# Depthwise sign convolution, NHWC: image loads of 128 rows instead of 112

**Profiler page.** The page is one execution under the profiler, slowest core; times in us unless marked ns, Lnnn a source line. Parts: engine busy times, 40 slices in busy tenths (PEclk is TensorE's granted clock), DMA queues, the critical chain, the costliest instruction groups (busy, mean ns, idle before and its releaser), DMA issues.

```text
span 1509.9 us, 32179 instructions
## 1 busy us (share of the span) xinstructions
PE 828.4 (55%) x12800; PEld 797.3 (53%) x12800; DVE 867.1 (57%) x1062; ACT 530.1 (35%) x1281; POOL 4.2 (0%) x18
## 2 busy tenths in 40 slices
PE   0794466536565644764455656447653656464570
PEld 0784366536465544664455646447653556463570
DVE  6894466436664645664656636556643666264670
ACT  0562334413343323343233424224441334243340
POOL 1000000000000000000000000000000000000000
PEclk9996778757876777786678858777866787577885
DMA  9999999999999999999999999999999999999999
GB/s 224 237 264 277 279 264 282 280 282 283 270 291 278 274 275 282 277 290 272 276 279 270 291 273 290 284 268 282 285 282 274 281 264 279 268 271 276 282 268 250
DMA packets 807521, 414.20 MB, mean 274 GB/s; under 512 B 4236, under 2 KB 807052, under 8 KB 807388
## 3 DMA queue, kind: packets, MB, share of 16 engines
q1 hardware_dynamic: 807388, 412.09, 110.4%
HBM read 206.55 MB, written 205.52 MB: 273 GB/s over the span
## 4 chain that ended last, share of the span: by engine, by line
DMA 55%; SPq 32%; PE 5%; issue 3%; DVE 2%; ACT 0%; DVEq 0%; ACTq 0%
DMA out_dram<-slots 52%; SPq L102 20%; SPq L106 12%; PE conv L231 4%; DMA slots<-x_dram 4%; DVE slots L291 1%; DVE signs L280 1%; SPq L132 1%; ACT unread L183 0%; PE averages L209 0%; DVE bands L249 0%; SPq L140 0%; DVEq L43 0%; SPq L111 0%; ACT stats L175 0%
## 5 line engine op out<-in xcount | busy, mean ns | idle before, releaser
L231 PE MATMUL conv<-signs,bands 112*128 112x112 fp8e4 x12288 | 792.8, 228 | 63.7 <-issue 36.9
L231 PEld LDWEIGHTS conv<-signs,bands 112*128 112x128 fp8e4 x12288 | 749.2, 106 | 87.5 <-issue 76.3
L183 ACT ACTIVATE unread<-slots 112x896 uint8<-112x896 f32 x512 | 481.7, 942 | 576.0 <-DMA slots<-x_dram 576.0
L280 DVE TENSOR_SCALAR signs<-slots,stats 112x896 fp8e4<-112x896 f32 x512 | 348.6, 681 | 493.1 <-ACT stats L175 492.8
L291 DVE TENSOR_TENSOR slots<-slots,conv 112x896 f32<-112x896 f32 x512 | 554.0, 1082 | 97.5 <-PE conv L231 96.8
L209 PE MATMUL averages<-stats,averager 112*112 112x2 f32 x512 | 92.5, 250 | 576.4 <-ACT unread L183 542.1
L209 PEld LDWEIGHTS averages<-stats,averager 112*112 112x112 f32 x512 | 81.7, 204 | 583.5 <-ACT unread L183 510.1
L175 ACT COPY stats<-averages 112x2 f32<-112x2 f32 x256 | 41.0, 160 | 356.1 <-PE averages L209 356.1
L183 ACT ACTIVATION_READ_ACCUMULATOR unread<-slots 112x1 f32 x512 | 95.8, 187 | 0.0
L273 DVE TENSOR_TENSOR bands<-mask,pattern 112x672 uint32<-112x672 uint32 x32 | 25.9, 850 | 0.0
L252 DVE TENSOR_SCALAR bands<-bands 112x6144 f32<-112x6144 f32 x1 | 3.4, 3360 | 10.7 <-DMA bands<-kern_dram 10.7
(11 more groups left out here) (5 smaller groups left out, 0.5 us busy)
## 6 DMA issues: line engine op xcount, KB each, us to landing
slots<-x_dram SPq DMA_DIRECT2D x128, 1568.0 KB, 14.3
out_dram<-slots SPq DMA_DIRECT2D x128, 1568.0 KB, 14.3
bands<-kern_dram SPq DMA_DIRECT2D x6, 126.0 KB
bands<-kern_dram SPq DMA_DIRECT2D x2, 84.0 KB
bands<-kern_dram SPq DMA_DIRECT2D x2, 42.0 KB
```

Source lines behind the costliest of these rows:

```text
L183: nc.scalar.activation(unread[:, g % 2, :, :], slots[:, slot, :, g * GC:(g + 1) * GC], ACT.Copy, accum_out=stats[:, slot, g:g + 1]).then_i ...
L231: product = nc.tensor.matmul(sums_to[:, c, 0:W], bands[:, at:at + FULL], signs[:, g % SIGN_BUFS, c // QC, dw:dw + W, c % QC], start=dw == ...
L280: nc.vector.tensor_scalar(signs[:, g % SIGN_BUFS, :, 1:W + 1, :], slots[:, slot, :, g * GC:(g + 1) * GC].rearrange("p w (q c) -> p q w c", ...
```

**Timings so far.**

| what | value |
|---|---|
| median of 3 runs | 1506.51 us (1504.19 to 1522.09) |
| the profiled execution, its own time | 1511.64 us |
| its span in the profile | 1509.9 us |
| busy: TensorE, VectorE, ScalarE | 828.4, 867.1, 530.1 us |
| data moved by DMA | 414.20 MB, mean 274 GB/s |
| packets of the kernel's own DMA queue | 807388 |

**Computes.**

```python
def _gn(v, G=32, eps=1e-5):                      # 32 groups of 8 channels
    B_, H_, W_, C_ = v.shape
    g = v.reshape(B_, H_, W_, G, C_ // G)
    m = jnp.mean(g, axis=(1, 2, 4), keepdims=True)
    s = jnp.var(g, axis=(1, 2, 4), keepdims=True)
    return ((g - m) / jnp.sqrt(s + eps)).reshape(v.shape)

def conv(x, kernel):                             # kernel 3 x 3 x 256 x 1
    xq, kq = ste_sign(x), ste_sign(kernel)       # +1 where >= 0, else -1
    rhs = kq.reshape(3, 3, 1, 256)
    return jax.lax.conv_general_dilated(xq, rhs, (1, 1), 'SAME',
        feature_group_count=256, dimension_numbers=('NHWC', 'HWIO', 'NHWC'))

x = x + conv(_gn(x), kernel)
```

**Modification.** The slots get 128 partitions instead of 112. A load of any image but the last brings 128 rows: the 112 of its image on partitions 0 to 111, and the first 16 rows of the next image on partitions 112 to 127, which nothing reads. Loads of the last image, and all stores, still have 112 rows. The loop over the turns in SyncE's program is written out, with constant addresses in place of registers. All engines read and write the same 112 partitions as before.

```diff
-        slots = sb("slots", [H, SLOTS, W, HC], F32)
+        slots = sb("slots", [FULL, SLOTS, W, HC], F32)
...
-        def dram_chunk(t, u, j):
-
+        x_rows = x.rearrange("b h w c -> (b h) w c")
+        out_rows = out.rearrange("b h w c -> (b h) w c")
+
+        def dram_chunk(t, u, j, rows):
             half, image = u // IMAGES, u % IMAGES
-            if isinstance(u, int):
-                return t[image, :, j * CW:(j + 1) * CW, half * HC:(half + 1) * HC]
-            return t[bass.ds(image, 1), :, j * CW:(j + 1) * CW,
-                     bass.ds(half * HC, HC)].rearrange("a h w c -> (a h) w c")
+            return t[image * H:image * H + rows, j * CW:(j + 1) * CW, half * HC:(half + 1) * HC]
...
             def load(u, slot, j):
-                sp.dma_start(slots[:, slot, j * CW:(j + 1) * CW, :],
-                             dram_chunk(x, u, j)).then_inc(loaded[slot], 16)
+                rows = FULL if u % IMAGES < IMAGES - 1 else H
+                sp.dma_start(slots[0:rows, slot, j * CW:(j + 1) * CW, :],
+                             dram_chunk(x_rows, u, j, rows)).then_inc(loaded[slot], 16)
 
             def store(u, slot, j):
-                sp.dma_start(dram_chunk(out, u, j),
-                             slots[:, slot, j * CW:(j + 1) * CW, :]).then_inc(stored[slot][j], 16)
+                sp.dma_start(dram_chunk(out_rows, u, j, H),
+                             slots[0:H, slot, j * CW:(j + 1) * CW, :]
+                             ).then_inc(stored[slot][j], 16)
...
-            refills = UNITS - SLOTS
-            rounds = refills // SLOTS
-            with sp.Fori(0, rounds) as r:
-                for s in range(SLOTS):
-                    turn(r * SLOTS + s, s, r, True)
-            for u in range(rounds * SLOTS, UNITS):
-                turn(u, u % SLOTS, u // SLOTS, u < refills)
+            for u in range(UNITS):
+                turn(u, u % SLOTS, u // SLOTS, u + SLOTS < UNITS)
```

More of the change, by code:

```diff
@@ L183, in unit_sums @@
                     nc.scalar.activation(unread[:, g % 2, :, :],
-                                         slots[:, slot, :, g * GC:(g + 1) * GC], ACT.Copy,
+                                         slots[0:H, slot, :, g * GC:(g + 1) * GC], ACT.Copy,
                                          accum_out=stats[:, slot, g:g + 1]).then_inc(sums_ready, 1)
@@ L280, in sign @@
                 nc.vector.tensor_scalar(signs[:, g % SIGN_BUFS, :, 1:W + 1, :],
-                                        slots[:, slot, :, g * GC:(g + 1) * GC].rearrange(
+                                        slots[0:H, slot, :, g * GC:(g + 1) * GC].rearrange(
                                             "p w (q c) -> p q w c", c=QC),
@@ L288, in add @@
                 dve.wait_ge(conv_ready, u * GROUPS + g + 1)
-                here = slots[:, slot, :, g * GC:(g + 1) * GC]
+                here = slots[0:H, slot, :, g * GC:(g + 1) * GC]
                 buffer = conv[(slot * GROUPS + g) % CONV_BUFS]
```

**Predicted.** The prediction took the kernel to be bound by its DMAs. From 1507 us it added 101 us for the added packets, giving 1608, and took off some 10 us for the shape: 1598 us, range 1455 to 1625 us.

**Outcome.** The kernel now needs 1.9% more time.

| kernel | median, us | all its runs, us | ratio to before, 95% interval |
|---|---|---|---|
| before | 1506.22 (4 runs) | 1504.19 to 1522.09 | |
| changed | 1537.24 (4 runs) | 1530.89 to 1542.58 | 1.0186 [1.0118, 1.0254] |

The change makes the kernel slower by 1.9%: 31 us between the two medians, 28 us by the ratio. The interval lies wholly above 1, but it has 2% inside it. The profiled execution of the changed kernel has a span of 1535.6 us, against 1509.9 us.

A forecast was written before the change was run, and what follows sets the result against it.

The forecast's parts named there:

- What bounds the kernel: Whole kernel: DMAs bound it, 412 MB at 273 GB/s; ScalarE waits 576 us for loads, so compute has time to spare.
- What the added bytes cost: In 120 of the 128 loads: 53,760 added packets, 27.5 MB, at 535 packets per us cost 101 us.
- a full queue pushing back: SyncE's load issues: 368 ns at the least, 5.3 us at the median; the difference is the queue's, not SyncE's own work.
- the term for the shape: Loads: 128 rows divide the partitions evenly in blocks of eight, perhaps a little cheaper per row; some 10 us taken off.
- strongest rival: 128 rows mend loads' spread: 6.8 to 6.3 us each, 120 loads give back 60 us, about 1450 us; over 2% faster 0.27.
- second rival: Loads: fullest part sets the time, added rows fill emptier ones; time stays near 1507 us; within 2% had chance 0.13.

**Why the prediction had the direction and missed the size.**

The prediction said 1598 us, 91 more than before; measured were 1537 us, 31 more. Its range, 1455 to 1625 us, holds the measured time, but it is so wide that it also holds a kernel 3% faster than before.

**The main cause.** Two large effects of opposite sign: the added rows cost about 101 us, and the shape of 128 rows on 128 partitions gives back about 73. The kernel was timed with the 128-row loads after its first 12 cut to the bytes of 112-row ones. It took 1448.0 us against 1510.6 before (ratio 0.957), 63 us less, with 5,376 packets more, an estimated 10 us. With the full rows it takes 1537.2 against 1506.2 (ratio 1.019), that is 93 us more than the cut version for 48,384 more packets. What is left of the two effects, some 28 us, is the slowdown. With the loads put back to 112 rows, and everything else of the change kept, the kernel took 1504.4 us against 1508.2 (ratio 0.998 [0.9945, 1.0015]), so nothing else in the change plays a part.

**What bounds the kernel: right.** The prediction said the DMAs bound it and compute has time to spare. Compute instructions cost the same after the change, and ScalarE's wait for loads grew from 576 to 612 us.

**What the added bytes cost: right.** It priced 53,760 added packets at the rate of the whole queue, 535 per us, 101 us. Between the version with the cut loads and the changed kernel, 48,384 packets cost 93 us, give or take 13, where that rate gives 90. It also read the 5.3 us that a load's issue holds SyncE as a full queue pushing back, and not as SyncE's own work. That fits, though no run tested it by itself: with 14% more bytes a load holds SyncE for 5.2 us at the median, and the shortest issue takes 0.4 us.

**What failed: the term for the shape.** The prediction took off "some 10 us", since 128 rows divide evenly into blocks of eight; no row gave that figure, and the measured gain is 63 us, or some 73 with the 5,376 extra packets of that version priced. A hint lay in the rows it quoted. Loads alone ran at 224 to 237 GB/s and the mixed stage at 280. Its forecast did not use that gap as a cost of the 112-row shape; only its strongest rival did. With all compute left out, loads of 112 rows run at 237 GB/s (225 when repeated later) and loads of 128 at 290, which is 6.8 and 6.3 us. With 101 - 73 us in the sum it would have come to 1535 us, close to the 1537 measured; with 10 it came to 1598.

**Why it did not end on the other side.** The strongest rival said that a load alone would go from 6.8 us to 6.3 with 128 rows, and that is what was measured. It then gave each of 120 loads that 0.5 us and came to 1450 us. But only the first 12 loads run alone. After that each load has a store beside it, and the pair went from 11.54 to 11.88 us. At equal bytes, a 112-row load alone takes 1.2 us more than the rate of 128 rows would give (6.8 against 5.5 us). In a pair the difference is 0.5 us (11.54 against 11.02 us, at the 291.5 GB/s of the version with cut loads). So with a store beside it the shape gains less than half, and 0.5 us is less than the 0.9 us that the added bytes cost a pair. The second rival said that the fullest part sets a load's time and the added rows come free. It is refuted as well: it would have left the time near 1507 us, and the loads alone were not equal but 7% apart.

**What the shape's cost is made of stays open.** It is not the distance between the rows in HBM, since rows 28 pixels apart instead of 112 gave 240 and 290 GB/s as well. It is no simple function of the bytes: loads of 120, 112, 96, 64 and 48 rows took 8.5, 6.8, 6.5, 4.6 and 5.0 us. The Trainium skill, "DMA: Bandwidth & Descriptors", section "Why a DMA increments its semaphore by 16 and not by 1", says that a DMA uses the largest number of engines up to 16 that divides the slowest dimension of both its sides. Here that is the row count, so it gives 15 engines for 120 rows and 16 for the others. The trace of the DMAs without compute agrees. Of the 16 increments of a 120-row load's semaphore, one came 0.2 us after the load's issue had ended and the other 15 came 10 to 13 us later. Of a 128-row load in the first phase all 16 came within 0.7 us. The busy share of the DMA engines fits as well: among the phases of loads alone it is 1.13 with 120 rows and 1.19 to 1.24 with all others. Fewer engines alone would not explain 8.5 us. By that rule the fullest engine has an estimated 8 rows at 120 as at 128, and 128 rows take 6.3 us. With 112 rows the 16 increments came as much as 4.3 us apart in the phases of loads alone, with 128 rows 1.2 us at most. So the parts of a 112-row load finished unevenly; what holds some of them back is not known. The Trainium skill, section "The descriptor swizzle" of the same page, adds that in a transfer to 128 partitions each engine writes one SBUF port; no run here shows it. The Trainium skill, "SBUF — State Buffer", section "Door 1: The DMA port swizzle", says that 64 partitions reach 8 of the 16 ports and gives some 218 GB/s for 8 ports. The 201 GB/s at 64 rows are near that. But by the same section 48 partitions reach the same 8 ports, and 48 rows ran at 138 GB/s. 112 and 96 partitions reach all 16 ports by its table, and they ran at 237 and 213 GB/s. So the number of ports reached does not foretell the rates. That blocks of seven rows make engines share ports is a guess that no run tried by itself.

**Also open** is why the kernel's mixed stage runs at 278 GB/s with 112 rows when the same order of stores and loads without compute ran at 292 GB/s. The kernel's wait for each store made no difference there (292 GB/s with and without it). Compute beside the DMAs does not look like the cause either. In the trace of the kernel before, cut into 300 stretches of 4 us from 100 to 1300 us, the rate was 264 GB/s on average where TensorE was busy for less than 10% of the stretch, and 279 where it was busy for more than 80%. Compute beside DMAs of this shape thus went with a higher rate, not a lower one.

**What to carry to other kernels.**

Where DMAs bound a kernel, compare the rate of the stretch in which one direction runs alone with the mixed rate: a lower rate of loads alone can be a cost of their shape, and a few phases of DMAs and nothing else measure it. Price padding to 128 partitions as two separate terms, the added packets at the queue's present rate and the shape's gain, and expect the gain to shrink where traffic in the other direction runs beside it, as it did here from 1.2 us a load to 0.5. If the padded rows could be useful ones, the gain would be free of the first term: with each later load cut to its old bytes the kernel was 4.3% faster.

**What the runs showed of the hardware that was not expected.**

Figures of loads and stores alone are from one execution.

- A load of 120 rows took 8.5 us, longer than 128 rows (6.3 us) and 112 rows (6.8 us); with such loads the whole kernel was 19% slower. One of the 16 increments of its semaphore came 10 to 13 us before the others.
- A load of 48 rows (5.0 us) took longer than one of 64 (4.6 us), and the rate of loads fell from 290 GB/s at 128 rows to 138 at 48 with the same runs of 512 bytes.
- Stores depended less on their shape: 112 rows left at 257 GB/s and 128 at 286, so 16 more rows cost 0.2 us (6.2 to 6.4 us).
- A load of 128 rows landed with all 16 increments of its semaphore within 1.2 us, and such loads ran at 290 GB/s in all three of their phases. The increments of a 112-row load came up to 4.3 us apart, and such loads ran at 225 to 240 GB/s.
- Loads and stores of 112 rows, alternating, ran at 292 GB/s, faster than either alone (237 and 257).
